# Output rows of a fused attention and expert kernel: gated products and their stores moved between engines, z and a key load moved

### Which function is being tuned?

```python
# x is (4, 4096, 1024) float32; 16 heads of 64; 8 experts, the best 2 kept
xn = _layernorm(x)
q = rope(rmsnorm(split(xn @ Wq.T + bq)))
k = rope(rmsnorm(split(xn @ Wk.T + bk)))
v = split(xn @ Wv.T + bv)
pattern = square(einsum('bqhd,bkhd->bhqk', q, k) / 64) * causal
z = einsum('bhqk,bkhd->bqhd', pattern, v)
s = xn + z @ Wo.T
logits = xn @ gate_w.T + gate_b              # top 2 of 8, softmax
g = silu(sum over the 2 experts of gate_score * (xn @ expert_w + expert_b))
return x + s * g
```

### What does the change do?

VectorE now makes the product with silu(y1) for the twelve rows, right behind the second sum of each row, with both halves in one instruction. For the last four rows it adds xn to z @ Wo.T from the bank and multiplies the sum with silu(y1), in halves; POOL's products and sums for them are gone, and ScalarE normalizes x in place for all rows. All sixteen row blocks are now added to out in DRAM, by stores that POOL issues; SyncE copies sixteen blocks of x to out beforehand instead of twelve, one every 6 pairs of steps instead of every 8. z for the first four row blocks is loaded by itself, and the rest behind the second gathers of y for the first three. The load of the second key and value block, kv 1, is issued at the start of the last projection group, right behind kv 0, instead of behind the group's second value tile. The plan charges VectorE 1.3 us more for each second O chunk.

```diff
--- before.py
+++ after.py
@@ -250,7 +250,7 @@
                         act = by_a
                         freed["C", c] = by_a + 0.1
                     else:
-                        dve = by_v
+                        dve = by_v + 1.3 * (kind == "O" and part == 1)
...
@@ -448,7 +448,6 @@
                 for w in range(C2)]
         yo = [f32(we[12 + i // 2], 2048 * (i % 2), 1024) for i in range(4)]
         xc = [f32(we[14 + i // 2], 2048 * (i % 2), 1024) for i in range(4)]
-        xnr = [f32(sb2, 27680 + 2048 * i, 1024) for i in range(2)]
...
@@ -518,11 +517,10 @@
         s_yo = [sem(f"y_stored{i}") for i in range(2)]
 
         s_xc = [sem(f"ld_xc{i}") for i in range(8)]
-        s_zr = sem("ld_z")
-        s_sil, s_xr, s_rs1, s_rs2, s_pr, s_pre = (
-            sem(n) for n in ("silu", "xn_row", "xn_gated", "rest", "gated",
-                             "x_copied"))
-        s_o, s_te = sem("o_mm"), sem("last_gated")
+        s_zr = [sem(f"ld_z{i}") for i in range(2)]
+        s_sil, s_xr, s_pr, s_pre = (
+            sem(n) for n in ("silu", "xn_row", "gated", "x_copied"))
+        s_o, s_te = sem("o_mm"), sem("last_summed")
...
@@ -658,14 +656,15 @@
             else:
                 E.wait_ge(s_cpy, int(n_cpy[i]))
 
-        def load_z(E, w):
-            for i in range(2):
-                E.wait_ge(s_zout[i], 16 * z_buf(NZ + i)[1])
-            for i in range(2, 6):
-                E.wait_ge(s_zout[i], 16 * (ZEARLY // 6))
-            E.dma_start(out=zall[w][:, 0:NZ // C2 * 512],
-                        in_=zsp_d[w, :, 0:NZ // C2 * 512]
-                        ).then_inc(s_zr, 16)
+        def load_z(E, w, part):
+            if part == 0:
+                for i in range(2):
+                    E.wait_ge(s_zout[i], 16 * z_buf(NZ + i)[1])
+                for i in range(2, 6):
+                    E.wait_ge(s_zout[i], 16 * (ZEARLY // 6))
+            lo, hi = ((0, 512), (512, NZ // C2 * 512))[part]
+            E.dma_start(out=zall[w][:, lo:hi], in_=zsp_d[w, :, lo:hi]
+                        ).then_inc(s_zr[part], 16)
 
...
@@ -710,6 +709,8 @@
                     load_kv(E, 0)
                     for u in range(4):
                         load_q(E, u)
+                    E.wait_ge(s_tr, RC)
+                    load_kv(E, 1)
                 if kind != "V":
                     m = int(n_kq[n]) - 1
                     if kind == "K":
@@ -734,9 +735,6 @@
                                 "w p c -> p w c"),
                             in_=vst[j % 3].rearrange("p (w c) -> p w c", w=C2)
                         ).then_inc(s_vout[j % 3], 16)
-                    if g == NG - 1 and q == 1:
-                        E.wait_ge(s_tr, RC)
-                        load_kv(E, 1)
...
@@ -746,7 +744,7 @@
             E.wait_ge(s_var, NKQ)
             E.wait_ge(s_kst[0], 16 * (NKQ // 4))
             load_kv(E, 2)
-            copy_at = {100 + 8 * rc: rc for rc in range(ROWS_IN)}
+            copy_at = {100 + 6 * rc: rc for rc in range(RCO)}
...
@@ -780,14 +778,6 @@
                                 in_=x_d[rc * 128:(rc + 1) * 128, :]
                                 ).then_inc(s_pre, 16)
 
-            for rc in range(ROWS_IN, RCO):
-                for half in range(2):
-                    E.wait_ge(s_last[half], rc - ROWS_IN + 1)
-                    E.dma_start(
-                        out=out_d[rc * 128:(rc + 1) * 128,
-                                  half * 512:(half + 1) * 512],
-                        in_=yo[rc % 4][:, half * 512:(half + 1) * 512]
-                    ).then_inc(s_lout[half], 16)
             for i in range(4):
                 E.wait_ge(s_out[i], 16 * (ROWS_IN // 4))
...
@@ -978,7 +968,9 @@
                 wait_bank(E, ch_bank[c][1])
                 if rc == 0 and half == 0:
                     E.wait_ge(s_wo, 32)
-                    E.wait_ge(s_zr, 16 * C2)
+                    E.wait_ge(s_zr[0], 16 * C2)
+                if rc == 4 and half == 0:
+                    E.wait_ge(s_zr[1], 16 * C2)
...
@@ -1223,12 +1215,7 @@
                 E.wait_ge(s_xc[rc], 16)
             else:
                 E.wait_ge(s_xc[4 + rc % 4], 16 * (rc // 4))
-            to = xc[rc % 4]
-            if rc >= ROWS_IN:
-                to = xnr[rc % 2]
-                if rc >= ROWS_IN + 2:
-                    E.wait_ge(s_rs2, rc - ROWS_IN - 1)
-            E.activation(to, xc[rc % 4], AF.Identity,
+            E.activation(xc[rc % 4], xc[rc % 4], AF.Identity,
                          scale=st_rs[:, rc:rc + 1], bias=st_nb[:, rc:rc + 1]
                          ).then_inc(s_xr, 1)
...
@@ -1584,6 +1571,11 @@
                 E.tensor_tensor(yo[k % 4][:, half * 512:(half + 1) * 512], p,
                                 xc[k % 4][:, half * 512:(half + 1) * 512],
                                 ALU.add).then_inc(s_cv, 1)
+                if half == 1:
+                    wait_chunk(E, c)
+                    E.wait_ge(s_sil, k + 1)
+                    E.tensor_tensor(yo[k % 4], yo[k % 4], y1[k], ALU.mult
+                                    ).then_inc(s_pr, 1)
             else:
...
@@ -1591,21 +1583,23 @@
                     yst[k % 2][:, half * 512:(half + 1) * 512], p,
                     gate_of(k), ALU.mult).then_inc(s_cv, 1)
 
-        def dve_last_rows(E, rc, half):
-            i = 2 * (rc - ROWS_IN) + half
-            to = yo[rc % 4][:, half * 512:(half + 1) * 512]
-            E.wait_ge(s_o, i + 1)
+        def dve_last_row(E, rc):
+            n = rc - ROWS_IN
+            E.wait_ge(s_xr, rc + 1)
+            E.wait_ge(s_out[rc % 4], 16 * (ROWS_IN // 4))
+            for half in range(2):
+                at = slice(half * 512, (half + 1) * 512)
+                E.wait_ge(s_o, 2 * n + half + 1)
+                E.tensor_tensor(yo[rc % 4][:, at], bank(tail_bank(n, half)),
+                                xc[rc % 4][:, at], ALU.add
+                                ).then_inc(s_te, 1)
             E.wait_ge(s_sil, rc + 1)
-            E.wait_ge(s_out[rc % 4], 16 * (ROWS_IN // 4))
-            E.tensor_tensor(
-                to, bank(tail_bank(rc - ROWS_IN, half)),
-                y1[rc][:, half * 512:(half + 1) * 512], ALU.mult
-            ).then_inc(s_te, 1)
-            if half == 1:
-                E.wait_ge(s_te, i + 1)
-                E.wait_ge(s_rs2, rc - ROWS_IN + 1)
-                E.tensor_tensor(to, to, xc[rc % 4][:, 512:1024], ALU.add
-                                ).then_inc(s_last[1], 1)
+            for half in range(2):
+                at = slice(half * 512, (half + 1) * 512)
+                E.wait_ge(s_te, 2 * n + half + 1)
+                E.tensor_tensor(yo[rc % 4][:, at], yo[rc % 4][:, at],
+                                y1[rc][:, at], ALU.mult
+                                ).then_inc(s_last[half], 1)
...
@@ -1669,8 +1663,7 @@
                         dve_chunk(E, c)
 
             for rc in range(ROWS_IN, RCO):
-                for half in range(2):
-                    dve_last_rows(E, rc, half)
+                dve_last_row(E, rc)
...
@@ -1700,23 +1693,10 @@
                     ap=idx[:, i:i + 1], axis=0), **add
             ).then_inc(s[rc % 6], 16)
 
-        def pool_rest(E, rc):
-
-            t, x = xnr[rc % 2], xc[rc % 4]
-            E.wait_ge(s_xr, rc + 1)
-            E.wait_ge(s_sil, rc + 1)
-            E.tensor_tensor(t, t, y1[rc], ALU.mult).then_inc(s_rs1, 1)
-            E.wait_ge(s_rs1, rc - ROWS_IN + 1)
-            E.tensor_tensor(x, x, t, ALU.add).then_inc(s_rs2, 1)
-
         def pool_row(E, rc):
-            wait_chunk(E, chunk_no["O", rc, 1])
-            E.wait_ge(s_sil, rc + 1)
-            E.tensor_tensor(yo[rc % 4], yo[rc % 4], y1[rc], ALU.mult
-                            ).then_inc(s_pr, 1)
             E.wait_ge(s_pr, rc + 1)
             if rc == 0:
-                E.wait_ge(s_pre, 16 * ROWS_IN)
+                E.wait_ge(s_pre, 16 * RCO)
             E.dma_start(out=out_d[rc * 128:(rc + 1) * 128, :],
                         in_=yo[rc % 4], accum_op=ALU.add
                         ).then_inc(s_out[rc % 4], 16)
@@ -1844,11 +1824,13 @@
                     for rc in range(3):
                         gather_sum(E, rc, False)
                     for w in range(C2):
-                        load_z(E, w)
+                        load_z(E, w, 0)
                     for rc in range(2):
                         load_xc(E, rc)
                     for rc in range(3):
                         gather_sum(E, rc, True)
+                    for w in range(C2):
+                        load_z(E, w, 1)
                     for rc in range(2, 4):
                         load_xc(E, rc)
...
@@ -1865,16 +1847,14 @@
                     gather_sum(E, rc + 7, False)
                 if 7 <= rc < 11:
                     gather_sum(E, rc + 5, True)
-                if rc >= 10:
-                    pool_rest(E, rc + 2)
-            for rc in range(ROWS_IN + 2, RCO):
-                pool_rest(E, rc)
```

(12 more changed lines are left out.)

### What does the profiler show before the change?

The page is one execution under the profiler, slowest core; times in us unless marked ns, Lnnn a source line. Parts: engine busy times, 40 slices in busy tenths (PEclk is TensorE's granted clock), DMA queues, the critical chain, the costliest instruction groups (busy, mean ns, idle before and its releaser), DMA issues.

```text
span 1117.2 us, 20769 instructions; the slowest of 8 cores (1102.9 to 1117.2 us)
## 1 busy us (share of the span) xinstructions
PE 935.9 (84%) x5784; PEld 352.9 (32%) x5784; DVE 652.0 (58%) x1011; ACT 676.9 (61%) x831; POOL 424.5 (38%) x384
## 2 busy tenths in 40 slices
PE   0818989889999963678889999999999768888985
PEld 0404444444445411222323333333332212222222
DVE  2529898989995543476734334343434644566674
ACT  3334646464455253687856666667667977867890
POOL 3315556565566754200012122122212414424566
PEclk9959999999999967798999999999999989989998
DMA  9992635445689999999365455666653999968972
GB/s 185 229 218 87 189 108 166 132 143 151 151 197 188 203 179 133 132 174 166 105 175 178 155 171 191 210 188 212 203 203 87 271 310 228 235 172 164 225 145 91
DMA packets 99881, 196.81 MB, mean 176 GB/s; under 512 B 14888, under 2 KB 50856, under 8 KB 99584
## 3 DMA queue, kind: packets, MB, share of 16 engines
q0 software_dynamic: 31120, 84.23, 35.7%
q1 hardware_dynamic: 68512, 111.00, 35.0%
q10 hardware_dynamic: 144, 0.26, 0.1%
HBM read 163.21 MB, written 63.77 MB: 203 GB/s over the span
## 4 chain that ended last, share of the span: by engine, by line
PE 64%; DMA 8%; DVE 8%; ACT 7%; issue 6%; SPq 5%; another core or an unknown queue 2%; DVEq 0%; ACTq 0%; POOL 0%; POOLq 0%
PE ps L1008 13%; PE ps L823 12%; PE ps L936 10%; PE ps L869 10%; PE ps L955 9%; DMA s_we<-yslots,s_idx 4%; ACT s_sb L1197 4%; PE ps L971 4%; DMA xnrows<-s_sb 2%; PE ps L993 2%; DMA yslots<-s_sb 2%; DVE s_sb L1546 2%; DVE s_sb L1543 1%; SPq L692 1%
## 5 line engine op out<-in xcount | busy, mean ns | idle before, releaser
L1197 ACT ACTIVATE s_sb<-ps 128x1024 bf16<-128x1024 f32 (+2 forms) x490 | 424.9, 920 | 178.5 <-PE ps L936 155.7
L936 PE MATMUL ps<-s_sb 64*128 64x512 bf16 (+3 forms) x1232 | 197.4, 367 | 78.7 <-ACT s_sb L1197 35.1
L955 PE MATMUL ps<-s_sb 128*64 128x512 bf16 (+3 forms) x1232 | 181.3, 376 | 2.3 <-ACT s_sb L1219 0.7
L823 PE MATMUL ps<-s_we 128*128 128x512 bf16 x768 | 175.6, 384 | 1.2 <-ACT s_we L1148 1.2
L1008 PE MATMUL ps<-s_we,s_sb 128*128 x624 | 168.2, 384 | 3.1 <-issue 1.1
L1546 DVE CAST s_sb<-ps 128x1024 bf16<-128x1024 f32 x78 | 94.8, 1216 | 88.8 <-PE ps L936 76.3
L936 PEld LDWEIGHTS ps<-s_sb 64*128 64x128 bf16 x1232 | 55.0, 94 | 223.6 <-issue 218.3
L869 PE MATMUL ps<-s_we 128*128 128x512 bf16 x512 | 120.5, 391 | 0.5 <-DVE s_we L1346 0.5
L1778 POOL TENSOR_TENSOR s_sb<-s_we 128x512 bf16<-128x512 f32 x64 | 80.4, 1277 | 87.8 <-DVE s_we L1346 87.7
L1346 DVE SCALAR_TENSOR_TENSOR s_we<-ps,s_bkT,s_we 128x512 f32<-128x512 f32 x128 | 88.7, 744 | 32.8 <-ACT s_sb L1168 32.3
L823 PEld LDWEIGHTS ps<-s_we 128*128 128x128 bf16 x768 | 73.7, 99 | 88.4 <-issue 6.6
(11 more groups left out here) (134 smaller groups left out, 931.5 us busy)
## 6 DMA issues: line engine op xcount, KB each, us to landing
s_we<-x SPq DMA_DIRECT2D x44, 512.0 KB, 8.1
s_we<-we POOLq DMA_DIRECT2D x16, 1024.0 KB
s_sb<-kvsp SPq DMA_DIRECT2D x8, 2048.0 KB, 16.4
s_sb<-kvsp SPq DMA_DIRECT2D x8, 1536.0 KB, 12.7
yslots<-s_sb POOLq DMA_DIRECT2D x20, 512.0 KB
yslots<-s_early POOLq DMA_DIRECT2D x19, 512.0 KB
s_we<-rope SPq DMA_DIRECT2D x8, 1024.0 KB, 9.8
kvsp<-s_sb SPq DMA_DIRECT2D x32, 256.0 KB, 6.9
```

The costliest lines, as they stand in the source:

```text
L823: mm = E.matmul(ptri[n % 3][:, eo * 512:(eo + 1) * 512], w[c // 4][:, c % 4 * D + ki * 128: c % 4 * D + ki * 128 + 128], xnT[g % 2][:, ki ...
L936: mm = E.matmul(bank(slot[i][0] + u)[:, off:512], kv[load_of[n]][64 * u:64 * u + 64, at:at + 128], qT[n % 4][64 * u:64 * u + 64, off:512], ...
L955: mm = E.matmul(pz[64 * u:64 * u + 64, off:512], kv[load_of[n]][:, at + u * 64:at + u * 64 + 64], pat[i % NPAT][:, u * 512 + off:(u + 1) * ...
L1197: E.activation(both_heads(pat[i % NPAT], off), pair(i, off), AF.Square).then_inc(s_act, 1)
```

### How long did it take before?

| what | value |
|---|---|
| median of the executions | 1117.72 us |
| profiled execution, its own time | 1118.93 us |
| its span (core 7, the slowest; cores 1102.9 to 1117.2) | 1117.2 us |
| PE busy, DVE, ACT, POOL | 84%, 58%, 61%, 38% of the span |
| PE in 40 slices of 27.9 us, tenths | 0818989889999963678889999999999768888985 |
| granted TensorE clock in the slices | 9959999999999967798999999999999989989998 |
| chain that ended last | PE 64%, DMA 8%, DVE 8%, ACT 7%, issue 6% |
| DMA queue of POOL, q0 | 84.23 MB, 35.7% of the 16 engines' span |
| DMA queue of SyncE, q1 | 111.00 MB, 35.0% |

### What did the forecast say?

Limits differ by stage: a transfer at the start of the output rows, PE busy 37.28 of 40 us in the rows. Sum: 1117.7 - 5 - 2 - 1.5 + 2.5 - 3 = about 1109 us, range 1098 to 1120.

### Faster or slower?

The kernel now needs 1.1% more time.

The changed kernel took 1130.27 us against 1116.63 us, medians of ten executions each. Both medians include a few executions in which the cores of one die ran long at a lower clock; the ratio of the comparison leaves these out and is 1.0108, with a 95% interval of 1.0069 to 1.0147: it is slower by about 12 us. The forecast was 1109 us.

A forecast was written before the change was run, and what follows sets the result against it.

The forecast's parts named there:

- The rows: Output rows: VectorE's added products cost 15 to 30 us over about 165 us, in which it idles nearly 30%; counted -2 us.
- POOL and VectorE do get into each other's way: Rows: a VectorE product took 1.79 us beside POOL's, mean 0.61; without POOL's 2.35 us product some VectorE time comes back.
- The end: Last four row blocks: VectorE's shorter sums and products, -1.5 us, and POOL's accumulating last stores, +2.5 us.
- the 1.5 forecast: End: two sums and two products per row take VectorE about 2.6 us without POOL instead of about 3; -1.5 us.
- The guess of 2.5 us for the stores: End: the last stores, now accumulating and issued by POOL, were guessed to add 2.5 us.
- The split z: Start of output rows: second gather of y about 6.5 us earlier, close to the whole 7.3 us wait; counted -5 us.
- The earlier key load: Key load moves some 20 us forward, out of a DMA jam; only the lighter traffic counts, -3 us.
- The forecast's strongest way to a slower kernel: Rows and end: products at 2.5 us hold PE up 1 us a row, adding stores end late; 1124 us, no separate chance.

### Why was the prediction wrong?

**What happened.** The kernel became slower by 1.08% (the ratio; medians 1130.27 us against 1116.63, forecast 1109), mainly for two reasons. VectorE could not take in the product of the twelve output rows, 1.225 us each, for nothing: the stretch between the 28th and the 32nd of the 32 copies of a finished z out of its bank went from 141.4 to 147.8 us. And the last stores now add into DRAM and are issued by POOL: the stretch behind the last z went from 18.6 to 23.7 us. Together that is 11.5 us. With the product given back to POOL and the new end left as it was, the first stretch was 142.1 us and the ratio to the kernel before 1.0054 instead of 1.0108; with both undone the ratio was 1.0039 (0.9990 to 1.0087).

**The rows, forecast at -2 us, were +6 us.** This is the step that failed most: the term was taken from the idle share of VectorE, nearly 30% in the rows, into which 15 to 30 us more would fit. Busy shares were the wrong measure. VectorE works through its instructions in order and empties banks that PE needs next, and ScalarE shares that work by a plan made when the program is built. On the plan of before, the product standing in that order made the stretch 147.7 us, and PE waited 10.3 us in it for VectorE instead of 4.8. With the same instruction cut to 64 columns (0.23 us) at the same place it was 141.4 us, and the wait 3.2: the duration itself is paid for. The plan of the change counts 1.3 us for the product and hands score copies to ScalarE. With this count alone, POOL making the products and all else as before, the stretch took 146.0 us (ratio 1.0051), and PE waited 15.8 us for ScalarE instead of 10.1. With the count in the plan it makes no difference whether VectorE's product is 1024 columns wide (147.8 us) or 64 (147.4). So the count hid the product, but its price was about as high as the product's. Every run in which POOL made the product on the old plan had 141.4 to 142.3 us.

**POOL and VectorE do get into each other's way,** and that step held in its mechanism: VectorE's squares in the rows went from 0.852 to 0.646 us on average. But the squares had been slowed mostly by what POOL made ahead for the last four rows (40 of 51 overlaps), and only 11 times by the product of the twelve (which met 24 of VectorE's masking products instead). With that product back on POOL and the new end kept, the stretch was as short as before (142.1 us), so the time that VectorE got back was no gain there.

**The end, forecast at +1 us in sum, was +5 us.** VectorE's last part became shorter by 1.1 us, close to the 1.5 forecast. The guess of 2.5 us for the stores was mis-sized: from VectorE's last product to the end of the span it became 6.3 us longer (5.0 to 11.3, medians over the cores). With the same stores from POOL not adding, 3.4 us came back, and a store of 256 KB landed in 2.5 us instead of 5.9. The other 2.9 us go with POOL as issuer. POOL's two issues for a row take 1.2 us when plain and 1.7 us when adding; what the rest of the 2.9 us consists of was not tried. The Trainium skill, "DMA: Bandwidth & Descriptors", section "SWDGE vs HWDGE vs iDMA", leaves accumulation to the GpSimd path; every adding store here was issued by POOL, and no run tried another engine for them.

**The split z, forecast at -5 us, gave about 1 us.** The wait itself went as forecast: VectorE's stop at the second gather fell from 8.3 us (two waits, slowest core) to 1.3 us, and the step in which it lay from 31.8 to 29.2 us. But the next step rose from 36.6 to 38.3 us, and it rose also in the runs with POOL's product (37.6 and 38.1). The time from the 26th to the 28th z was 68.4 us before and 67.4 after. Why the next step grew was not tried.

**The earlier key load, forecast at -3 us, shows no gain.** The fifth z ended at 462.5 us against 464.6, and between 459.1 and 464.3 us in the other runs that have this load early. The waits for query loads near the start of the loop stayed: 39.5 us before and 36.9 after on core 0, 27.2 and 38.7 on core 3. The profile of before had shown no wait on the load that was moved, and that should have set the term to zero. With only this load, the split z and the copies left of the change the ratio was 1.0039, so together they are no gain that can be measured; none of them was run by itself.

**The other side.** The forecast's strongest way to a slower kernel was VectorE's products in order ahead of the score copies and late adding stores, at 1124 us. That was the direction taken, though each product took 1.2 us and not 2.5, and the plan of the change moved the waits from VectorE to ScalarE. It was given too little weight because of VectorE's idle share.

### What carries over to other kernels?

Before an engine with "30% idle" gets more work, look at what stands behind that work in its order: if it empties banks that PE waits for, much of the added work can reach the end (here 6 us for nine products of 11 us in sum), and handing the other copies to the second engine can cost as much. A static plan tuned to one division of work is part of the kernel: change a cost in it alone once, and time it, to see what the new order costs by itself. Keep adding stores off the last rows, where nothing hides their landing.

### What did the runs show of the hardware?

An adding store of 256 KB from SBUF to DRAM landed in 5.9 us where the plain one from the same queue took 2.5 us and the one from SyncE 2.3 us; its packets held the DMA engines for 58.6% of the 23 us at the end of the changed kernel, against 23.0% of the 24 us there with plain stores, for the same 2.10 MB.

A masking product of VectorE over 128x256 bf16 took 2.58 us while a POOL product of 2.73 us ran and 0.28 us alone, a factor of nine: it began 0.31 us behind POOL's and ended 0.16 us behind it.

PE's matmuls take part in such a loss through the clock. In the four steps with VectorE's full product on the old plan PE was busy 128.2 us, and 125.6 us with the narrow one, for the same matmuls; the granted clock of the slowest cores was 0.91 and 0.95.
